# The normalised x of a two-layer attention kernel, split and transposed by DMAs instead of by TensorE

### What is the reference?

```python
xn = layernorm(x); q, k, v = xn @ Wq + bq, xn @ Wk + bk, xn @ Wv + bv
k, v = masked(k), masked(v)
q = softmax(q, over the head's channels); k = softmax(k, over the positions)
y = q @ (k.T @ v)                                # per head
h = layernorm(y) * (1 + scale(cond)) + shift(cond)
x = x + silu(h) @ W_out + b_out                  # input of the next layer
```

### What was edited?

From unit 2 on, x_high and x_low read xn from SBUF in its own layout and write the fp16 parts to a new tile x_parts. Two DMAs with transpose, issued from SP, then write the parts to xh_t and xl_t, and the products wait for those DMAs. The bank b_xt and TensorE's transposes stay for units 0 and 1. The stores of the results come on the same queue, some between transposes. The order of steps in the programs of GpSimd, VectorE, ScalarE and TensorE is a new one as well (not shown).

```diff
+BY_PE = 2
...
+        x_parts = two("x_parts", [128, 2, 512], F16)
...
+        def wait_x(eng, part, u):
+
+            if u < BY_PE:
+                wait(eng, part, u + 1)
+            else:
+                eng.wait_ge(S[f"{part}t{u % 2}"], 16 * (u // 2 - BY_PE // 2 + 1))
...
+            def transpose_x(u):
+                p = u % 2
+                for part, to, name in ((0, xh_t, "xh"), (1, xl_t, "xl")):
+                    wait(sp, name, u + 1)
+                    wait(sp, "k", u - 1)
+                    wait(sp, "qc", u - 1)
+                    wait(sp, "v", u - 1)
+                    sp.dma_start(by_seq(to[p][:, :]), by_seq(x_parts[p][:, part, :]), transpose=True
+                                 ).then_inc(S[f"{name}t{p}"], 16)
+
+            def store(u):
+                wait(sp, "res", u + 1)
+                sp.dma_start(rows(out, u), slots(u)).then_inc(S["dout"], 16)
...
-            load_mask_rows(1, 2)
-            for u in range(FIRST[1], NU):
-                wait(sp, "res", u + 1)
-                sp.dma_start(rows(out, u), slots(u)).then_inc(S["dout"], 16)
+            transpose_x(2); load_mask_rows(1, 2); transpose_x(3); transpose_x(4); transpose_x(5); transpose_x(6)
+            transpose_x(7); transpose_x(8); transpose_x(9); transpose_x(10); transpose_x(11); transpose_x(12)
+            transpose_x(13); transpose_x(14); store(8); transpose_x(15); store(9); store(10); store(11); store(12)
+            store(13); store(14); store(15)
...
             def x_norm(u):
                 p, n = u % 2, UNITS[u][2]
                 wait(pool, "xrstd", u + 1)
-                wait(pool, "xt", u - 1)
+                wait(pool, "xt", min(u - 1, BY_PE))
+                wait(pool, "xh", u - 1)
+                wait(pool, "xl", u - 1)
                 for i in range(n):
...
             def x_low(u):
                 p = u % 2
                 wait(dve, "xh", u + 1)
+                if u >= BY_PE:
+                    if u - 2 >= BY_PE:
+                        wait_x(dve, "xl", u - 2)
+                    nc.vector.scalar_tensor_tensor(out=x_parts[p][:, 1, :], in0=flat(xn[p][:, :, :]), scalar=1.0,
+                                                   in1=x_parts[p][:, 0, :], op0=ALU.add, op1=ALU.subtract
+                                                   ).then_inc(S["xl"], 1)
+                    return
                 wait(dve, "k", u - 1)
...
             def x_high(u):
+                if u >= BY_PE:
+                    wait(act, "xnorm", u + 1)
+                    if u - 2 >= BY_PE:
+                        wait_x(act, "xh", u - 2)
+                        wait(act, "xl", u - 1)
+                    nc.scalar.activation(x_parts[u % 2][:, 0, :], flat(xn[u % 2][:, :, :]), ACT.Copy, bias=1.0
+                                         ).then_inc(S["xh"], 1)
+                    return
                 wait(act, "xt", u + 1)
...
             def k_of(u):
                 l, f, n = UNITS[u]
                 p = u % 2
-                wait(pe, "xh", u + 1)
+                wait_x(pe, "xh", u)
...
-                wait(pe, "xl", u + 1)
+                wait_x(pe, "xl", u)
```

More of the change, by code:

```diff
@@ L131, in cond_attention @@
         RL = {n: [sem(f"r_{n}{l}") for l in (0, 1)] for n in "shift fold_ps w_fold w_hi w_lo ob film mask_zero".split()}
-        names = ("xsums xstat xadj xrstd xnorm xt xh xl qm qmax qmaxt qmaxT qc eq k kmax kexp krsum ekn ekt ek "
+        names = ("xsums xstat xadj xrstd xnorm xt xh xl xht0 xht1 xlt0 xlt1 qm qmax qmaxt qmaxT qc eq k kmax kexp krsum ekn ekt ek "
                  "v vs kv at y qrsum ynorm ysums ystat yadj yrstd z zt u th h out res dout")
@@ L276, in _ @@
             nc.gpsimd.tensor_copy(ident16[:], ident[:]).then_inc(R["ident"], 1)
[L277 to L285, removed]
+            shapes(0); x_rstd_of(0); x_norm(0); x_rstd_of(1); x_norm(1); x_rstd_of(2); x_norm(2); shapes(1)
+            k_norm(0); x_rstd_of(3); x_norm(3); x_rstd_of(4); k_norm(1); x_norm(4); x_rstd_of(5); k_norm(2)
+            x_norm(5); y_rstd_of(0); x_rstd_of(6); y_norm(0); k_norm(3); x_norm(6); y_rstd_of(1); y_norm(1)
+            x_rstd_of(7); k_norm(4); x_norm(7); y_rstd_of(2); x_rstd_of(8); y_norm(2); x_norm(8); k_norm(5)
+            y_rstd_of(3); y_norm(3); k_norm(6); x_rstd_of(9); y_rstd_of(4); x_norm(9); y_norm(4); x_rstd_of(10)
+            k_norm(7); x_norm(10); y_rstd_of(5); y_norm(5); k_norm(8); x_rstd_of(11); y_rstd_of(6); y_norm(6)
+            k_norm(9); x_norm(11); y_rstd_of(7); x_rstd_of(12); y_norm(7); x_norm(12); k_norm(10); x_rstd_of(13)
+            y_rstd_of(8); x_norm(13); y_norm(8); k_norm(11); y_rstd_of(9); y_norm(9); x_rstd_of(14); x_norm(14)
+            k_norm(12); y_rstd_of(10); y_norm(10); x_rstd_of(15); k_norm(13); x_norm(15); y_rstd_of(11); y_norm(11)
             k_norm(14); y_rstd_of(12); y_norm(12); k_norm(15); y_rstd_of(13); y_norm(13); y_rstd_of(14); y_norm(14)
@@ L501, in _ @@
             dve.wait_ge(R["consts"], 2)
[L502 to L531, removed]
@@ L532, in _ @@
-            y_stat_of(15); residual(12); silu(13); silu(14); residual(13); residual(14); silu(15); residual(15)
+            vector_columns(); shift_of(0); x_sums_a(0); x_sums_b(0); x_sums_a(1); x_stat_of(0); x_sums_b(1)
+            x_sums_a(2); cond_halves(); mask_parts_0(); x_stat_of(1); fold_weights(0); shift_of(1); x_sums_b(2)
+            low_weights(0); x_low(0); x_stat_of(2); q_max(0); out_bias(0); x_sums_a(3); k_max(0); x_sums_a(4)
+            cond_silus(); x_low(1); x_sums_b(3); x_sums_b(4); x_stat_of(3); q_max(1); k_rsum_of(0); x_sums_a(5)
@@ new lines, in _ @@
+            x_low(2); x_stat_of(4); k_max(1); mask_parts_1(); valid_columns(); x_sums_b(5); x_sums_a(6)
+            x_stat_of(5); k_rsum_of(1); attn_of(0); cond_columns(); k_max(2); x_low(3); x_sums_b(6); q_max(2)
+            q_rsum_of(0); x_sums_a(7); y_scale(0); k_rsum_of(2); x_stat_of(6); y_sums_of(0); x_low(4); attn_of(1)
+            y_stat_of(0); k_max(3); film_columns(1); q_max(3); x_sums_b(7); q_rsum_of(1); x_stat_of(7); k_rsum_of(3)
+            y_scale(1); film_columns(0); y_sums_of(1); attn_of(2); x_low(5); y_stat_of(1); k_max(4); fold_weights(1)
@@ new lines, in _ @@
+            silu(0); out_bias(1); q_rsum_of(2); q_max(4); k_rsum_of(4); attn_of(3); residual(0); y_scale(2)
+            x_sums_a(8); y_sums_of(2); x_sums_b(8); y_stat_of(2); x_stat_of(8); silu(1); k_max(5); x_low(6)
+            q_rsum_of(3); q_max(5); residual(1); y_scale(3); k_rsum_of(5); x_sums_a(9); y_sums_of(3); attn_of(4)
+            y_stat_of(3); x_low(7); k_max(6); x_sums_b(9); silu(2); q_rsum_of(4); q_max(6); k_rsum_of(6); y_scale(4)
+            x_stat_of(9); y_sums_of(4); attn_of(5); y_stat_of(4); residual(2); low_weights(1); q_max(7)
@@ new lines, in _ @@
+            x_sums_a(10); k_max(7); x_low(8); x_sums_b(10); q_rsum_of(5); x_stat_of(10); y_scale(5); silu(3)
+            k_rsum_of(7); attn_of(6); y_sums_of(5); x_low(9); residual(3); y_stat_of(5); k_max(8); q_max(8)
+            x_sums_a(11); q_rsum_of(6); x_sums_b(11); k_rsum_of(8); y_scale(6); x_stat_of(11); y_sums_of(6)
+            attn_of(7); y_stat_of(6); k_max(9); silu(4); x_low(10); q_rsum_of(7); k_rsum_of(9); q_max(9); y_scale(7)
+            residual(4); y_sums_of(7); x_sums_a(12); y_stat_of(7); x_sums_b(12); silu(5); x_stat_of(12); k_max(10)
@@ new lines, in _ @@
+            attn_of(8); silu(6); residual(5); q_max(10); x_low(11); x_sums_a(13); q_rsum_of(8); x_sums_b(13)
+            y_scale(8); k_rsum_of(10); y_sums_of(8); x_stat_of(13); y_stat_of(8); residual(6); attn_of(9)
+            x_sums_a(14); x_low(12); q_max(11); k_max(11); q_rsum_of(9); y_scale(9); x_sums_b(14); y_sums_of(9)
+            k_rsum_of(11); x_stat_of(14); attn_of(10); y_stat_of(9); silu(7); k_max(12); x_low(13); q_max(12)
+            q_rsum_of(10); y_scale(10); residual(7); y_sums_of(10); x_sums_a(15); y_stat_of(10); k_rsum_of(12)
@@ new lines, in _ @@
+            silu(8); x_sums_b(15); x_stat_of(15); attn_of(11); x_low(14); k_max(13); q_max(13); q_rsum_of(11)
+            y_scale(11); k_rsum_of(13); y_sums_of(11); y_stat_of(11); attn_of(12); k_max(14); silu(9); q_max(14)
+            residual(8); q_rsum_of(12); x_low(15); y_scale(12); k_rsum_of(14); y_sums_of(12); attn_of(13)
+            y_stat_of(12); silu(10); silu(11); k_max(15); residual(9); q_rsum_of(13); y_scale(13); attn_of(14)
+            k_rsum_of(15); q_max(15); y_sums_of(13); y_stat_of(13); silu(12); residual(10); q_rsum_of(14)
@@ L534, in _ @@
+            y_scale(14); y_sums_of(14); attn_of(15); y_stat_of(14); residual(11); q_rsum_of(15); y_scale(15)
+            y_sums_of(15); y_stat_of(15); residual(12); silu(13); silu(14); residual(13); residual(14); silu(15)
+            residual(15)
         @block.scalar
@@ L630, in tanh @@
                 nc.scalar.activation(wide(tanh_t[u % 2], u), wide(u_t[u % 2], u), ACT.Tanh).then_inc(S["th"], 1)
[L632 to L640, removed]
@@ L641, in _ @@
```

(76 more changed lines are left out.)

### What did one profiled run look like?

One profiled execution on the slowest core, in us unless ns is written; L12 is line 12 of the kernel. 1 busy time (PEld: TensorE's weight loads), 2 busy tenths in 40 slices (PEclk: granted clock), 3 DMA queues, 4 the chain that ended last, 5 costly groups with the idle time before them and its releaser, 6 DMA issues.

```text
span 143.9 us, 3845 instructions
## 1 busy us (share of the span) xinstructions
PE 129.9 (90%) x1085; PEld 104.9 (73%) x1085; DVE 123.4 (86%) x446; ACT 113.0 (78%) x384; POOL 120.8 (84%) x246
## 2 busy tenths in 40 slices
PE   6997699999999999999999799999998999795560
PEld 2335487779788877979788697887887888694450
DVE  3796699999999999999999889999995978968531
ACT  1954779989778987999789699999797989837630
POOL 7397589999999999999999999999999992994500
PEclk9999999999999999999999999999999999999999
DMA  4507910000000000000000000000000220202242
GB/s 146 167 5 247 301 41 2 2 0 0 5 7 2 5 0 0 7 0 0 2 0 5 2 0 7 0 2 0 5 0 0 75 77 0 75 5 73 75 139 79
DMA packets 9319, 5.61 MB, mean 39 GB/s; under 512 B 604, under 2 KB 8912, under 8 KB 9298
## 3 DMA queue, kind: packets, MB, share of 16 engines
q1 hardware_dynamic: 9168, 5.32, 12.4%
q10 hardware_dynamic: 130, 0.05, 0.1%
HBM read 3.23 MB, written 2.10 MB: 37 GB/s over the span
## 4 chain that ended last, share of the span: by engine, by line
POOL 46%; PE 15%; DVE 13%; issue 12%; DMA 6%; ACT 2%; SPq 2%; POOLq 0%; DVEq 0%; ACTq 0%
POOL yn L258 14%; POOL ekn_t L267 11%; POOL xn L242 8%; POOL y_rstd L250 7%; POOL x_rstd L234 6%; DMA xs<-in_x_dram 6%; PE b_out L831 3%; DVE y_sums L479 2%; DVE h_t L448 2%; DVE x_sums L393 1%; DVE y_sb L469 1%; DVE xl_t L417 1%; PE b_y L806 1%; PE b_kv L792 1%; ACT mask_rows L545 1%
## 5 line engine op out<-in xcount | busy, mean ns | idle before, releaser
L258 POOL TENSOR_SCALAR yn<-y_sb,y_adj,y_rstd 128x128 f32<-128x128 f32 x64 | 29.5, 474 | 1.4
L596 ACT ACTIVATE u_t<-b_v,film_b,film_a 128x128 f32<-128x128 f32 x64 | 24.1, 464 | 7.3 <-PE b_v L814 7.2
L242 POOL TENSOR_SCALAR xn<-xs,x_adj,x_rstd 128x128 f32<-128x128 f32 x64 | 28.6, 460 | 1.3
L267 POOL TENSOR_SCALAR ekn_t<-ek_t,k_rsum 128x128 f32<-128x128 f32 x64 | 24.0, 392 | 5.3 <-DVE k_rsum L455 5.2
L605 ACT ACTIVATE ek_t<-b_k,k_nmax 128x128 f32<-128x128 f32 x64 | 22.8, 382 | 0.9 <-DVE k_nmax L434 0.8
L234 POOL TENSOR_TENSOR x_rstd<-x_adj,neg_half 128x4 f32<-128x4 f32 x16 | 17.2, 1076 | 2.9 <-ACT x_adj L553 2.7
L806 PE MATMUL b_y<-attn,eq_t 128*128 128x144 f32 (+1 forms) x128 | 18.4, 287 | 0.0
L250 POOL TENSOR_TENSOR y_rstd<-y_adj,neg_half 128x4 f32<-128x4 f32 x16 | 16.5, 1033 | 2.1 <-ACT y_adj L553 2.1
L831 PEld LDWEIGHTS b_out<-w_raw,h_t 128*128 128x128 f32 x128 | 16.8, 192 | 0.5
L831 PE MATMUL b_out<-w_raw,h_t 128*128 128x128 f32 x128 | 16.9, 275 | 0.0
L806 PEld LDWEIGHTS b_y<-attn,eq_t 128*128 128x128 f32 x128 | 16.5, 190 | 0.4
(11 more groups left out here) (130 smaller groups left out, 360.6 us busy)
## 6 DMA issues: line engine op xcount, KB each, us to landing
xs<-in_x_dram SPq DMA_DIRECT2D x8, 256.0 KB, 5.1
out_dram<-xs SPq DMA_DIRECT2D x8, 256.0 KB, 2.3
w_raw<-in_weights_dram SPq DMA_DIRECT2D x2, 256.0 KB, 3.8
w_emb<-in_emb_w_dram SPq DMA_DIRECT2D x1, 512.0 KB, 3.9
mask_rows<-mparts SPq DMA_DIRECT2D x5, 8.0 KB, 1.8
cond_sb<-in_cond_dram SPq DMA_DIRECT2D x1, 32.0 KB, 3.7
vec_rows<-in_vectors_dram ACTq DMA_DIRECT2D x1, 10.0 KB
bias_row<-in_vectors_dram ACTq DMA_DIRECT2D x1, 4.0 KB
```

What stands on the lines that cost most here:

```text
L242: last = nc.gpsimd.tensor_scalar(xn[p][:, i, :], slots(u)[:, i, :], x_adj[p][:, 0, i:i + 1], x_rstd[p][:, i:i + 1], ALU.add, ALU.mult)
L258: last = nc.gpsimd.tensor_scalar(yn[p][:, i, :], y_sb[p][:, one(i)], y_adj[p][:, 0, i:i + 1], y_rstd[p][:, i:i + 1], ALU.add, ALU.mult)
L267: last = nc.gpsimd.tensor_scalar(ekn_t[p][:, one(i)], ek_t[p][:, one(i)], k_rsum[p][:, i:i + 1], 1.0, ALU.mult, ALU.mult)
L596: last = nc.scalar.activation(u_t[u % 2][:, one(i)], b_v[:, one(i)], ACT.Identity, bias=film_b[:, col:col + 1], scale=film_a[:, col:col + 1])
```

### What were the times without the change?

| | |
|---|---|
| median of 3 | 146.28 us (146.16 to 147.78) |
| profiled execution, and its span | 145.65 us, 143.9 us |
| PE (TensorE) busy | 129.9 us, 90% |
| VectorE (DVE) busy | 123.4 us, 86% |
| ScalarE (ACT) busy | 113.0 us, 78% |
| GpSimd (POOL) busy | 120.8 us, 84% |
| chain that ended last, by engine | POOL 46%, PE 15%, DVE 13%, issue 12% |
| transposes of xn, all 64 | 9.8 us of PE |
| store of 256 KB, issue to landing | 2.3 us median |
| mask rows of 8 KB, issue to landing | 1.8 us median |

### What happened to the run time?

The edit cost 7.3% of the run time.

The changed kernel takes 157.49 us (median of 4, 156.74 to 158.74) against 146.86 us before (146.16 to 147.78): ratio 1.0728, interval 1.0627 to 1.0829. It is slower by 10.6 us.

A forecast was written before the change was run, and what follows sets the result against it. GpSimd was taken to bound the kernel from 35 to 115 us. 146.3 - 2 (TensorE's relief) + 6 (collisions on GpSimd) + 1 (last unit's latency) was given as 151, rounded to 150.8 us, range 143.5 to 163.

The forecast's parts named there:

- GpSimd binds from 35 to 115 us: Between 35 and 115 us GpSimd sets the pace, busy 24.14 of 25, 29.34 of 30 and 24.41 of 25 us.
- The low part's two SBUF inputs: In x_low, fourteen more operations reading two SBUF tensors each cost GpSimd 0.3 to 0.6 us, about 6 us together.
- A pair of transposes: Per unit on SP's queue, two 128 KB DMA transposes take 3 to 5 us, mostly hidden under a period of about 8.
- TensorE's relief: From 35 to 115 us, removing 56 of 64 transposes (8.6 us of TensorE) gives back no more than about 2 us.
- the last unit's latency: At the end, the last unit has nothing to hide its DMA transposes behind: about 1 us added.
- the collisions: VectorE's x_low with two SBUF inputs meeting GpSimd's work: about 6 us on GpSimd, the engine that binds.
- the other two terms: TensorE's relief between 35 and 115 us, minus 2 us, and the last unit's unhidden DMA latency, plus 1 us.

The follow-up runs named there:

- with the queue's stall in place: The changed kernel, mask rows left where the change put them, only x_low's second operand of units 2 to 15 moved to PSUM: 153.48 us, ratio 1.0462.

### Why the kernel became slower, and why the prediction was right or wrong

The main cause is one DMA's place in SP's program, the second is the place of one operand.

- **Main cause: SP's queue was held up.** The change issues three small copies, the second layer's mask rows (first used by unit 8), between the DMA transposes of unit 2 and those of unit 3. They wait until ScalarE has cleared the rows (35.88 us), so unit 3's transposes, whose data were ready at 29.8 and 31.0 us, were issued at 37.9 and 39.3 us. TensorE waited 5.2 us for the first of them, and the units behind it with it. With the mask rows issued after unit 5's transposes, and nothing else changed, the kernel took 151.8 us instead of 157.5: 5.7 of the 10.6 us.
- **Second cause: VectorE's operation for the fp16 low part of x (x_low) now reads two SBUF tensors and holds GpSimd back.** With the mask rows moved and one of the two inputs taken from PSUM (it then computes other numbers, in the same time), the kernel took 147.0 us, 4.7 us less and level with the 146.9 us before. The same swap in the other direction, made in the kernel before alone, cost it 3.3 us (149.8 against 146.6). A GpSimd group that meets the operation is in most cases longer by about 0.43 us (ekn_t 1.84 against 1.41). This agrees with the Trainium skill, SBUF — State Buffer, section "Who interferes with whom": a VectorE instruction with two SBUF inputs contends with a GpSimd instruction that reads SBUF, and one with at most one SBUF input, outside the two-port modes, does not.

The prediction said slower, 150.8 us, in a range of 143.5 to 163. Point by point:

- *GpSimd binds from 35 to 115 us, and none of its work is removed.* Right from 60 us on: there GpSimd is busy 54.45 of 55 us of the changed kernel (29.67 + 24.78). From 35 to 60 us it was busy 16.33 of 25 us, held up by the queue.
- *The low part's two SBUF inputs cost about 6 us on GpSimd.* The mechanism was right, read in the trace before from h_t, another VectorE operation with two SBUF inputs. The pause of 0.69 us that the prediction read there is more than the price, though: the whole group took 2.19 us, 0.48 more than an undisturbed 1.71.

```profile
64.36 2.19 POOL L242 TENSOR_SCALAR xn<-xs,x_adj,x_rstd 128x128 f32<-128x128 f32 x4
```

On GpSimd's busy time the 6 us were nearly right: 5.7 us with the mask rows later (124.7 against 119.0), 5.1 with the queue's stall in place (124.1 against 119.0). On the kernel's time it was 4.7 and 4.0 us, a fifth to a third below the forecast, so about 1 us of what GpSimd lost did not reach the end.
- *A pair of transposes takes 3 to 5 us, and the order fetches x early enough to hide most of it.* The size was right: each lands 2.4 us after its issue, the second is issued about 1.35 us after the first, together 3.8 us. A unit's period was shorter than the 8 us that the prediction gave it (y_scale of units 0 to 15 in the kernel before: 29.3 to 129.9 us, so 6.7 us), but still above the pair. The hiding was right for every unit but one; with the old order of steps, and the mask rows later, the kernel took 160.3 us and TensorE waited on the low part in unit after unit.
- *The sum had no term for the queue.* This is the step that failed. The prediction compared the pair's duration with the unit's period and did not read SP's program, which was in the diff: a DMA that waits for ScalarE stood ahead of two that TensorE needs. That missing term, 5.7 us, turned 3 per cent into 7. The order that was to hide the transposes could not, for unit 3, because they were not issued when their data were ready.
- *TensorE's relief gives back at most 2 us.* Not measured by itself. With both causes taken out, in the profiled executions, the delay against the kernel before was 4.0 us at unit 1's y_scale, VectorE's step that scales y (39.2 against 35.2 us) and 1.4 us at unit 15's (131.3 against 129.9 us), both at the same place in VectorE's program (to one step). By this measure the later units ran some 2.6 us faster, a little more than the prediction allowed, and the first ones lost 4 us for which it had no term. How much of the 2.6 us is TensorE's relief and how much the new order was not separated. In the changed kernel this gain does not appear: its delay grows from 12.1 to 13.0 us between the same two points.
- *About 1 us for the last unit's latency.* Not measured by itself. The delay of y_scale fell from 14.2 us at unit 14 (139.1 against 124.9 us) to 13.0 at unit 15, so nothing of it shows.
- *The sum of the terms.* 146.3 - 2 + 6 + 1 is 151.3, not 150.8; the half microsecond changes nothing. With the mask rows later the kernel took 151.8 us, close to the forecast, and that is in part luck: the collisions cost less than 6 us, and the net gain of 1 us from the other two terms did not show.

What stays open: the 4 us that the first units lose in the new order. With unit 0's steps put back in the old order, and the mask rows later, the kernel took 151.3 us (149.6 to 152.4) against 151.8, which decides nothing at the end.

### What carries over to other kernels?

An engine that issues DMAs runs its program in order, so read it like any other engine's: for each new DMA ask what stands ahead of it and what that waits for. Put a copy that is needed late behind the ones that are needed soon. When an input moves from PSUM to SBUF on VectorE, count the SBUF inputs of the operation: beside a full GpSimd a second one costs, and the trace of the kernel before may already show the price on another operation. Where a change trades TensorE's work for DMA latency, the order of steps may have to change with it, as it had to here, and both have to be judged together.

### What did the runs show of the hardware?

- A DMA transpose of a 128x512 fp16 tile from SBUF to SBUF occupied SP's queue for 1.19 us (a store of 256 KB 0.41 us) and landed 2.4 us after issue, as soon as a plain store of twice the bytes (256 KB, 2.3 us). The Trainium skill, Advanced Engine Details and Errata, section "X-Bar Transpose (TRN2)", states that transpose DMAs are as fast as regular ones. By latency the trace agrees; by bytes this one moved half as many in the time.
- TensorE's granted clock fell after it had stood idle. In the changed kernel it had no matmul from 35.6 to 40.8 us, and the matmuls of 128x512 after it took 0.63 us instead of 0.38, the lower of its two levels. The mean clock from 40 to 50 us was 0.71. So this stall on a DMA was paid twice, once as the wait and once as slower matmuls behind it. These runs do not part the two shares.
- The two SBUF inputs did not lengthen VectorE's operation in the median (0.68 against 0.67 us; the means of 0.71 and 0.67 us make some 0.5 us over 14 of them). The price was mostly on GpSimd's side, where the busy time rose by 5.7 us: a reader who looks only at the changed instruction sees nothing.
